# Attention with a top-2 mixture of experts on one core: first stacks written by engines, norms and routing spread over the first units, experts after unit 17, gates by tanh, registers read a slot ahead

## The chip, the cores and the metric

The kernel runs on one core of one Trainium2 chip. The metric is the device time of one execution in microseconds (us). Before the change the median of three runs is 662.34 us (661.56 to 662.95). Durations in this document come from one profiled execution, which took 663.33 us in all, 661.3 us of them inside the profiled span.

## The reference, cut to what matters

```python
x = h                                    # (4, 512, 128): batch, tokens, width; 2048 tokens
xn = (x - mean) / sqrt(var + 1e-5)       # over the width
# attention, 16 heads of 64, no mask
q, k, v = xn @ Wq, xn @ Wk, xn @ Wv      # (4, 512, 16, 64) each
probs = softmax(q k^T / 8)               # per batch and head, 512 x 512
s = layer_norm(xn + (probs v) @ Wo) * gamma + beta
# mixture of experts, 8 experts, inner width 352, each token goes to its best 2
p = softmax(xn @ router^T); w1, w2 = the two largest of p
y = sum over the two: w * down_e( silu(gate_e xn) * up_e xn )
out = x + s * silu(y)
```

All inputs and the output are float32.

## The kernel before, in words

The five engines run hand-written instruction streams, and semaphores join them. The attention is cut into 32 **units**: unit u is a pair of heads (8 pairs) of one batch (4 batches). A unit has four **steps** n = 4u to 4u+3, each for one head (kind A or B) and half of the 512 queries. In a step TensorE multiplies q with k (`scores`, into the PSUM banks called score), VectorE takes the row maxima (`maxima`, tile exp_bias), ScalarE writes the exponentials and their sums (`exps`), VectorE inverts the sums (`inverse`), GpSimd scales the rows (`normalise`), TensorE transposes them into the banks tr (`transposes`), and ScalarE and VectorE copy one bank each to probsT (`copy_probsT`). After four steps TensorE multiplies with v (`attend`), ScalarE copies the product (`copy_attn`), TensorE applies Wo (`out_project`), and VectorE adds it to the running sum (`add_proj`).

q and k of unit u+1 are projected during unit u (`project`), in three passes over high and low parts (hi, lo), because the products run on a rounded type. ScalarE copies the high part (`q_high`, `k_high`), VectorE subtracts it to get the low one (`q_low`, `k_low`), and SyncE moves the four results by twelve DMAs into **stacks**: q_stack holds q_hi over q_lo, k_hi_stack and k_lo_stack hold a copy twice. `scores` reads stacks only. v of unit u+2 is projected in unit u.

Before the loop the kernel norms the tokens of groups 0 to 2 (a group is a batch), splits all weights into hi and lo, projects unit 0 and two chunks of v, and moves unit 0's stacks. Group 3 is normed in unit 0. Routing (router logits, the two best experts, a sort position for each of the 4096 picks) stands on VectorE in units 1 to 4. GpSimd scatters the token rows by position into DRAM in units 4 to 11 (`scatter`, four DMAs a unit), after it has filled that memory with zeros before the loop.

The experts run between units 11 and 12 (`MOE_AT`) in 39 **slots** of 128 rows. In a slot TensorE transposes a tile of rows (`transpose_rows`), multiplies with the gate and up weights (`gate_and_up`), transposes the hidden tile of the slot before (`transpose_hidden`) and multiplies the one before that with the down weights (`down_product`). The expert's number decides which weights are read, so TensorE's sequencer loads it from memory into a register (`expert`, L940), once for the gate and once for the down product of each slot. In units 12 to 19 GpSimd gathers the results (`gather`), and VectorE combines two of them for a token (`combine`). In units 15, 17, 19 and 21 the gate silu(y) of one batch is made: ScalarE an exponential, VectorE a sum and a reciprocal, GpSimd four products and sums (`gates`). The last norms stand in units 16, 19, 26 and at the end (`last_statistics`), and the output in the unit after each (`finish`).

Every engine takes its instructions strictly in the written order. An instruction that waits holds all that stand behind it.

## Time and profile before

| what | value |
|---|---|
| median of three runs | 662.34 us |
| the profiled execution | 663.33 us, of which span 661.3 us |
| TensorE (PE) busy | 582.7 us, 88% |
| VectorE (DVE) busy | 422.6 us, 64% |
| ScalarE (ACT) busy | 372.2 us, 56% |
| GpSimd (POOL) busy | 277.6 us, 42% |
| share of the chain that ended last | PE 70%, DVE 8%, issue 7%, POOL 7%, ACT 3%, DMA 2% |
| mean granted clock of TensorE | 0.956 |

In the profile PE is TensorE and PEld its weight loads, PEq its sequencer, DVE VectorE, ACT ScalarE, POOL GpSimd, SPq the SyncE queue. `L899` is a line of the kernel. A row such as `probs<-score,exp_bias` names what is written and what is read. The time in brackets is how long the engine had been idle, and the name behind the arrow is what released it. The names of tiles can be shared: `down` is also the memory of the f32 tokens and of the gates, `wqkv` that of the gate weights and `up_w` that of the gathered rows. PEclk 1.00 is 2.4 GHz and 0.50 is 1.2 GHz. The modelled ends of matmuls overlap; the distance of two starts is what one costs.

### The profile page before, as it was taken

Reading aid. Unit: us, or ns where it says so; the run is one execution under the profiler, and the core shown is the slowest. Engines: PE = TensorE matmul, PEld = TensorE weight load, DVE = VectorE, ACT = ScalarE, POOL = GpSimd, SP = SyncE. Lnnn points to the kernel's source line nnn. Section 1 sums busy time; section 2 is a strip of 40 time slices with the busy share of each in tenths; the row PEclk is TensorE's granted clock in tenths of the full one; section 3 lists DMA queues with packets and bytes.
Section 4 is the critical chain, followed back from the end, with each engine's and each line's share of the span. In section 5 each row is a group of like instructions: output and inputs, shape, how many; then the busy total and the mean of one; then the engine's idle time right before and its main releaser. Section 6 shows DMA issues by size and latency. Waiting matters only on the chain.

```text
span 661.3 us, 10768 instructions
## 1 busy us (share of the span) xinstructions
PE 582.7 (88%) x3288; PEld 418.1 (63%) x3288; DVE 422.6 (64%) x815; ACT 372.2 (56%) x866; POOL 277.6 (42%) x369
## 2 busy tenths in 40 slices
PE   3379979999999599999999998788699999999993
PEld 2257757777766377766667765466576677777661
DVE  4475888767765133343367796979498567787653
ACT  2265656776766133333377775456366667767650
POOL 5033235666666100000056676853836433433430
PEclk9578999999999699999999999989799999999997
DMA  6754466855544111111144553244444444554500
GB/s 213 200 135 97 96 183 187 220 144 139 139 119 112 41 50 54 51 49 51 34 104 122 144 134 89 80 117 123 96 103 106 97 96 107 123 140 106 117 0 17
DMA packets 51862, 71.64 MB, mean 108 GB/s; under 512 B 8928, under 2 KB 24288, under 8 KB 51680
## 3 DMA queue, kind: packets, MB, share of 16 engines
q1 hardware_dynamic: 49056, 64.13, 38.8%
q0 software_dynamic: 2752, 6.82, 3.8%
q8 instruction: 30, 0.49, 0.3%
q14 instruction: 24, 0.20, 0.1%
HBM read 12.26 MB, written 8.32 MB: 31 GB/s over the span
## 4 chain that ended last, share of the span: by engine, by line
PE 70%; DVE 8%; issue 7%; POOL 7%; ACT 3%; DMA 2%; SPq 1%; POOLq 0%; DVEq 0%; ACTq 0%
PE tr L914 15%; PE misc L925 12%; PE score L955 9%; PE score L899 8%; PE score L900 7%; PE tr L975 4%; PE misc L935 3%; POOL probs L333 3%; DVE exp_bias L669 3%; ACT probs L440 2%; PE misc L963 2%; PE misc L856 2%; PE misc L858 2%; PE misc L857 2%; POOL up_w L354 2%
## 5 line engine op out<-in xcount | busy, mean ns | idle before, releaser
L333 POOL TENSOR_SCALAR probs<-probs,inv_sum 128x512 f32<-128x512 f32 x256 | 175.7, 698 | 303.7 <-DVE inv_sum L676 303.5
L669 DVE TENSOR_REDUCE exp_bias<-score 128x2 f32<-128x1024 f32 x128 | 155.9, 1218 | 71.2 <-PE score L900 70.6
L440 ACT ACTIVATE probs<-score,exp_bias 128x512 f32<-128x512 f32 x256 | 173.2, 686 | 26.7 <-DVE exp_bias L669 24.0
L914 PE MATMUL tr<-ident,probs 128*128 128x128 f32 x1024 | 140.6, 281 | 22.7 <-POOL probs L333 14.4
L914 PEld LDWEIGHTS tr<-ident,probs 128*128 128x128 f32 x1024 | 120.0, 145 | 42.3 <-POOL probs L333 17.6
L899 PE MATMUL score<-k_hi_stack,q_stack 128*128 128x512 f32 x256 | 115.5, 451 | 11.8 <-DMA k_lo_stack<-k_lo 11.0
L925 PE MATMUL misc<-probsT,v 128*64 128x512 f32 x512 | 116.9, 598 | 0.9 <-DVE probsT L686 0.9
L686 DVE COPY probsT<-tr 128x512 f32<-128x512 f32 x128 | 87.6, 685 | 32.6 <-PE tr L914 31.7
L452 ACT ACTIVATE probsT<-tr 128x512 f32<-128x512 f32 x128 | 77.0, 602 | 50.6 <-PE tr L914 47.5
L900 PE MATMUL score<-k_lo_stack,q_stack 128*128 128x512 f32 x256 | 103.5, 404 | 0.0
L899 PEld LDWEIGHTS score<-k_hi_stack,q_stack 128*128 128x128 f32 x256 | 50.0, 196 | 41.7 <-issue 24.1
L925 PEld LDWEIGHTS misc<-probsT,v 128*64 128x64 f32 x512 | 34.1, 136 | 60.9 <-issue 60.9
L900 PEld LDWEIGHTS score<-k_lo_stack,q_stack 128*128 128x128 f32 x256 | 50.3, 197 | 6.1
L440 ACT ACTIVATION_READ_ACCUMULATOR probs<-score,exp_bias 128x1 f32 x256 | 51.9, 203 | 0.0
L711 DVE TENSOR_TENSOR probs<-score,probs 128x352 f32<-128x352 f32 x39 | 20.5, 525 | 47.4 <-PE score L955 47.4
L459 ACT ACTIVATE attnT<-misc 128x512 f32<-128x512 f32 x32 | 19.2, 599 | 53.7 <-PE misc L925 53.7
L419 ACT ACTIVATE q_hi<-misc 128x512 fp32r<-128x512 f32 x32 | 19.2, 599 | 53.7 <-PE misc L858 53.7
L472 ACT ACTIVATE probs<-score 128x352 f32<-128x352 f32 x39 | 18.1, 464 | 55.5 <-PE score L955 55.5
L955 PE MATMUL score<-wqkv,probsT 128*128 x78 | 34.4, 524 | 4.0 <-issue 1.9
L354 POOL DMA_INDIRECT up_w<-results,position_int x32 | 34.0, 1063 | 7.5 <-issue 7.5
L935 PEld LDWEIGHTS misc<-wo,attnT 128*128 128x128 f32 x256 | 33.3, 191 | 4.3 <-issue 1.6
L342 POOL DMA_INDIRECT sorted_rows<-xn,position_int x32 | 32.6, 1020 | 7.5 <-issue 7.5
(134 smaller groups left out, 726.9 us busy)
## 6 DMA issues: line engine op xcount, KB each, us to landing
k_hi_stack<-k_hi SPq DMA_DIRECT2D x128, 128.0 KB
k_lo_stack<-k_lo SPq DMA_DIRECT2D x128, 128.0 KB
q_stack<-q_hi SPq DMA_DIRECT2D x64, 128.0 KB
q_stack<-q_lo SPq DMA_DIRECT2D x64, 128.0 KB
sorted_rows<-rows POOLq DMA_DIRECT2D x4, 640.0 KB, 8.7
rows<-sorted_rows SPq DMA_DIRECT2D x39, 64.0 KB, 1.8
results<-probsT SPq DMA_DIRECT2D x39, 64.0 KB, 1.5
wqkv<-gate_up_in SPq DMA_DIRECT2D x1, 1408.0 KB, 6.7
```

Source lines behind the costliest of these rows:

```text
L333: nc.gpsimd.tensor_scalar(probs[:, kind, it, :], probs[:, kind, it, :], inv_sum[:, kind, it:it + 1], 1.0, ALU.mult, ALU.mult)\
L354: nc.gpsimd.indirect_dma_start(out=gathered[:, t % RING, k, :], out_offset=None, in_=results, in_offset=bass.IndirectOffsetOnAxis(ap=posit ...
L440: nc.scalar.activation(probs[:, kind, it, :], score[:, it, :], ACT.Exp, bias=exp_bias[:, kind, it:it + 1], accum_out=exp_sum[:, kind, it:i ...
L452: nc.scalar.activation(probsT[:, u % 2, kind, :, it * P:(it + 1) * P], tr[0][:].rearrange("p (j i) -> p j i", i=P), ACT.Copy).then_inc(cop ...
L669: nc.vector.tensor_reduce(exp_bias[:, kind, its], score[:, its, :], AX_X, ALU.max, negate=True)\
L686: nc.vector.tensor_copy(probsT[:, u % 2, kind, :, it * P:(it + 1) * P], tr[1][:].rearrange("p (j i) -> p j i", i=P)).then_inc(copied_by_dv ...
L899: nc.tensor.matmul(score[:, it, :], q, k_hi_stack[:, slot, kind, :], start=True, stop=False)
L900: nc.tensor.matmul(score[:, it, :], q, k_lo_stack[:, slot, kind, :], start=False, stop=True)\
L914: last = nc.tensor.transpose(tr[j][:, jt * P:(jt + 1) * P], probs[:, kind, it, jt * P:(jt + 1) * P], ident[:])
L925: last = nc.tensor.matmul(bank[kind * DH:(kind + 1) * DH, :], v[:, u // 2 % V_SLOTS, jt, at + kind * DH:at + (kind + 1) * DH], probsT[:, s ...
L935: last = nc.tensor.matmul(bank[:, it * D:(it + 1) * D], attnT[:, it * P:(it + 1) * P], wo[:, u % PAIRS, :], start=True, stop=True)
L955: nc.tensor.matmul(to[:, 0:INTER], rows_t[:, i % 2, :], weights[:, bass.ds(at, INTER)], start=True, stop=True).then_inc(ready, 1)
```

## The change

- **Unit 0's stacks.** The weights of pair 0 are written twice side by side (`first_w_hi`, `first_w_lo`, per kind), so a projection leaves both copies of a head in one bank. ScalarE and VectorE write the stacks from the banks (`first_high`, `first_q_low`, `first_k_low`), with no DMA. TensorE multiplies the identity 14 and 3 times (`warm_up`). Group 0 is normed in two halves.
- **Norms and weights.** Group g is normed in unit g-1. The weights are split in six parts (`SPLITS`) over the start and units 0 to 3. v of unit u is projected in unit u. On ScalarE `copy_probsT(n - 2)` now stands ahead of `exps(n)`; TensorE's `scores` waits for each exponential by itself.
- **Routing.** Logits come in units 1 to 3, and the rest of the routing on VectorE in units 3 to 9, one piece at the end of each unit. The zeros of the sorted rows are moved by SyncE in units 2 and 3. The scatter runs in units 9 to 16.
- **Experts** run between units 17 and 18. Their first four tiles of rows are loaded at the end of SyncE's unit 17. The register is read once a slot, one slot ahead (`read_expert`). The last down products stand among the scores and projections of unit 18.
- **Gates.** silu(y) = (y/2)(1 + tanh(y/2)), the half in the weights. ScalarE makes the tanh, VectorE one product (`gates`) and, a unit later, that with gamma (`times_gamma`); GpSimd has two operations (`times_beta`, `add_x`) in two places. `finish` is cut into `center` and `finish`. All moved to units 21 to 30 and the end.

The diff, cut to its core:

```diff
-SPLITS = [slice(0, 2), slice(2, PAIRS)]
+SPLITS = [((1, 2), (0, 2)), ((0, 2), (2, 3)), ((2, 4), (0, 3)), ((4, 6), (0, 3)), ((6, 8), (0, 3)), ((0, 1), (0, 2))]
+WARM_UP = 14
-MOE_AT = 12
-SCATTER_FROM = 4
+COUNT_AT = 7
+SCATTER_FROM = 9
+MOE_AT = 18
-STATS_AT = [16, 19, 26]
-FINISH_AT = [u + 1 for u in STATS_AT]
+STATS_AT, CENTER_AT, FINISH_AT = [22, 27, 29], [24, 28, 30], [26, 28, 30]
...
+            def first_high(kind):
+                q_bank, k_bank = first_stack(kind)
+                act.wait_ge(first_ready, 2 * kind + 1)
+                nc.scalar.activation(q_stack[:, 0, kind, :], q_bank[:], ACT.Copy).then_inc(first_hi_ready, 1)
+                act.wait_ge(first_ready, 2 * kind + 2)
+                nc.scalar.activation(k_hi_stack[:, 0, kind, :], k_bank[:], ACT.Copy).then_inc(first_hi_ready, 1)
...
-                exps(n)
-                if u >= 1:
-                    copy_probsT(n - 2)
-                if u + 2 < UNITS and u != 3:
-                    copy_v(u + 2, first_bank(u))
+                    copy_probsT(n - 2)
+                    exps(n)
+                    copy_v(u)
...
-            def gates(b):
-                own = of_group(gate, b)
-                nc.gpsimd.tensor_tensor(own, own, sig, ALU.mult).then_inc(gate_step, 1)
-                nc.gpsimd.tensor_tensor(sig, own, b_all, ALU.mult).then_inc(gate_step, 1)
-                nc.gpsimd.tensor_tensor(own, own, g_all, ALU.mult).then_inc(gate_step, 1)
-                nc.gpsimd.tensor_tensor(of_group(x, b), of_group(x, b), sig, ALU.add).then_inc(gate_ready_for, 1)
+            def times_beta(b):
+                nc.gpsimd.tensor_tensor(sig, of_group(gate, b), beta[:].unsqueeze(1).to_broadcast([P, BT, D]), ALU.mult)\
+                    .then_inc(beta_step, 1)
+            def add_x(b):
+                nc.gpsimd.tensor_tensor(of_group(x, b), of_group(x, b), sig, ALU.add).then_inc(x_ready_for, 1)
...
-            def sigmoid(b):
-                nc.vector.tensor_scalar(sig, sig, 1.0, None, ALU.add).then_inc(sig_step, 1)
-                nc.vector.reciprocal(sig, sig).then_inc(sig_ready, 1)
+            def gates(b):
+                nc.vector.scalar_tensor_tensor(out=own, in0=sig, scalar=1.0, in1=own, op0=ALU.add, op1=ALU.mult).then_inc(silu_step, 1)
+            def times_gamma(b):
+                nc.vector.tensor_tensor(own, own, gamma[:].unsqueeze(1).to_broadcast([P, BT, D]), ALU.mult).then_inc(gate_ready_for, 1)
...
-            def expert(i):
-                return nc.tensor.value_load(expert_int[0:1, i:i + 1], min_val=0, max_val=EXPERTS - 1)
+            def read_expert(i):
+                expert = nc.tensor.value_load(expert_int[0:1, i:i + 1], min_val=0, max_val=EXPERTS - 1)
+                gate_at[i], down_at[i] = expert * INTER, expert * (NC * D)
+                pe.compute_val(gate_at[i])
+                pe.compute_val(down_at[i])
...
                 for i in range(SLOTS):
                     if i + 1 < SLOTS:
+                        read_expert(i + 1)
                         transpose_rows(i + 1)
                     gate_and_up(i)
```

**TensorE at the start.** Before, from its first matmul through the projection of q (bank misc), that of k and the first pass for v (`misc<-w_hi,xT_hi`):

```order
L850 MATMUL tr<-ident,xn 128x128 x4
L856 MATMUL misc<-xT_hi,w_hi 128x512
L857 MATMUL misc<-xT_lo,w_hi 128x512
L858 MATMUL misc<-xT_hi,w_lo 128x512
L856 MATMUL misc<-xT_hi,w_hi 128x512
L857 MATMUL misc<-xT_lo,w_hi 128x512
L858 MATMUL misc<-xT_hi,w_lo 128x512
L850 MATMUL tr<-ident,xn 128x128 x4
L868 MATMUL misc<-w_hi,xT_hi 128x256
```

And in the changed kernel, from its first matmul through three of the four projections (kind A's q and k into misc, kind B's q into tr; kind B's k and then the first scores follow):

```order
L979 MATMUL score<-ident 128x128 x14
L984 MATMUL tr<-ident,xn 128x128 x4
L979 MATMUL score<-ident 128x128 x3
L988 MATMUL misc<-xT_hi,first_w_hi 128x512
L989 MATMUL misc<-xT_lo,first_w_hi 128x512
L990 MATMUL misc<-xT_hi,first_w_lo 128x512
L988 MATMUL misc<-xT_hi,first_w_hi 128x512
L989 MATMUL misc<-xT_lo,first_w_hi 128x512
L990 MATMUL misc<-xT_hi,first_w_lo 128x512
L988 MATMUL tr<-xT_hi,first_w_hi 128x512
L989 MATMUL tr<-xT_lo,first_w_hi 128x512
L990 MATMUL tr<-xT_hi,first_w_lo 128x512
```

The two projections of unit 0 became four, v moved out of the start, and matmuls on the identity stand ahead of it and in it.

**TensorE and its sequencer in a slot of the experts.** Before, from the down product of one slot to the register load for the next down product (`score<-wqkv` is the gate, `score<-up_w` the up product, L963 the transpose of the hidden tile; ISA and REGISTER_ALU are the sequencer's own arithmetic on registers):

```order
L975 MATMUL tr<-down,probsT 128x128
L946 MATMUL misc<-ident,rows 128x128
L940 TENSOR_LOAD expert_int
L940 ISA x2
L950 REGISTER_ALU
L955 ISA
L955 MATMUL score<-wqkv,probsT 128x352
L955 REGISTER_ALU
L955 MATMUL score<-up_w,probsT 128x352
L963 MATMUL misc<-ident,probs 128x128 x2
L963 MATMUL misc<-ident,probs 96x128
L940 TENSOR_LOAD expert_int
```

And now, from the down product of one slot to just ahead of the next:

```order
L1121 MATMUL tr<-down,probsT 128x128
L1087 TENSOR_LOAD expert_int
L1087 ISA x2
L1089 ISA
L1096 MATMUL misc<-ident,rows 128x128
L1103 ISA
L1103 MATMUL score<-wqkv,probsT 128x352
L1103 REGISTER_ALU
L1103 MATMUL score<-up_w,probsT 128x352
L1111 MATMUL misc<-ident,probs 128x128 x2
L1111 MATMUL misc<-ident,probs 96x128
L1121 ISA
```

One load of the register stands in a slot instead of two, and it moved from behind the transpose of the rows (L946, now L1096) to ahead of it.

**GpSimd where the first gate is made.** Before, in units 15 and 16 (the four products and sums are L372 to L377):

```order
L333 TENSOR_SCALAR probs<-probs,inv_sum 128x512 x6
L354 DMA up_w<-results,position_int 128x128 x3
L372 TENSOR_TENSOR down<-down 128x512
L374 TENSOR_TENSOR down<-down,beta 128x512
L375 TENSOR_TENSOR down<-down,gamma 128x512
L377 TENSOR_TENSOR x<-x,down 128x512
L333 TENSOR_SCALAR probs<-probs,inv_sum 128x512 x2
```

Now, in units 21 and 22:

```order
L364 TENSOR_SCALAR probs<-probs,inv_sum 128x512 x6
L385 DMA up_w<-results,position_int 128x128 x3
L401 TENSOR_TENSOR down<-down,beta 128x512
L364 TENSOR_SCALAR probs<-probs,inv_sum 128x512 x2
L385 DMA up_w<-results,position_int 128x128
L364 TENSOR_SCALAR probs<-probs,inv_sum 128x512 x2
L406 TENSOR_TENSOR x<-x,down 128x512
L364 TENSOR_SCALAR probs<-probs,inv_sum 128x512 x4
```

Two of the four operations left GpSimd, and the two that remain stand apart.

## Rows read from the trace of the kernel before

**Rows 1.** Busy time by stretch: length, then each engine, clock, DMA share, GB/s.

```profile
0.00:28.67 28.67, 6.50 (x26) 5.24 (x26) 13.90 (x47) 8.77 (x13) 9.93 (x28) 0.84 0.78 220
28.67:45.21 16.54, 13.11 (x53) 10.35 (x53) 10.82 (x24) 8.81 (x22) 5.10 (x7) 0.71 0.69 167
45.21:184.70 139.49, 134.11 (x788) 97.06 (x786) 99.75 (x187) 91.64 (x220) 72.14 (x95) 0.98 0.57 144
184.70:213.31 28.61, 28.39 (x170) 20.49 (x168) 19.38 (x30) 20.06 (x48) 19.07 (x25) 1.00 0.49 129
213.31:329.15 115.84, 103.30 (x548) 73.83 (x547) 39.91 (x117) 39.14 (x80) 3.02 (x4) 0.96 0.17 47
329.15:514.60 185.45, 164.68 (x925) 117.00 (x925) 142.47 (x239) 113.42 (x268) 116.91 (x138) 0.95 0.44 109
514.60:661.30 146.70, 132.62 (x788) 94.16 (x786) 96.39 (x171) 90.38 (x216) 51.47 (x74) 0.98 0.39 90
```

**Rows 2.** Timeline of the start: start and duration in us, engine, line, idle before.

```profile
4.43 0.87 DVE L541 BATCH_NORM_STATS2 stats<-x 128x6 f32<-128x128 f32 x4 [4.43 <-DMA x<-x_in]
6.07 1.03 POOL L307 TENSOR_TENSOR first_rstd<-var_eps,minus_half 128x4 f32<-128x4 f32 x1 [4.03 <-DVE var_eps L550]
8.47 1.11 DVE L557 TENSOR_SCALAR xn<-x,first_mean_var,first_rstd 128x128 f32<-128x128 f32 x4
12.23 0.79 PE L856 MATMUL misc<-xT_hi,w_hi 128*128 128x512 f32 x1 [1.41 <-DVE xT_lo L563]
13.91 0.60 ACT L419 ACTIVATE q_hi<-misc 128x512 fp32r<-128x512 f32 x1 [2.46 <-PE misc L858]
15.82 0.69 DVE L581 TENSOR_TENSOR k_lo<-misc,k_hi 128x512 fp32r<-128x512 f32 x1 [0.59 <-ACT k_hi L423]
28.67 0.80 PE L899 MATMUL score<-k_hi_stack,q_stack 128*128 128x512 f32 x1 [11.02 <-DMA k_lo_stack<-k_lo]
32.15 0.60 ACT L419 ACTIVATE q_hi<-misc 128x512 fp32r<-128x512 f32 x1 [10.79 <-PE misc L858]
37.76 2.52 SPq L239 DMA_DIRECT2D k_lo_stack<-k_lo  x4
```

**Rows 3.** Timeline of unit 1: the router's logits.

```profile
53.84 3.64 PE L877 MATMUL misc<-router,down 128*128 128x8 f32 x32
```

**Rows 4.** Timeline around the experts: first rows, first and last hidden, scores after.

```profile
220.34 0.45 PE L946 MATMUL misc<-ident,rows 128*128 128x128 f32 x1 [6.96 <-DMA rows<-sorted_rows]
225.13 0.53 DVE L711 TENSOR_TENSOR probs<-score,probs 128x352 f32<-128x352 f32 x1 [3.10 <-PE score L955]
324.90 0.53 DVE L711 TENSOR_TENSOR probs<-score,probs 128x352 f32<-128x352 f32 x1 [1.22 <-PE score L955]
329.15 0.50 PE L899 MATMUL score<-k_hi_stack,q_stack 128*128 128x512 f32 x1 [0.38 <-DVE probsT L718]
```

**Rows 5.** One slot, 241.47 to 244.24: TensorE, and its sequencer's loads (ns, then starts).

```profile
L940 PEldq TENSOR_LOAD <-expert_int x2: 301/305/309, 241.9 to 243.2; - x2
241.47 0.85 PE L955 MATMUL score<-wqkv,probsT 128*128 x2
243.75 0.27 PE L946 MATMUL misc<-ident,rows 128*128 128x128 f32 x1
244.24 0.85 PE L955 MATMUL score<-wqkv,probsT 128*128 x2 [0.22 <-issue]
```

**Rows 6.** Timeline and TensorE's waits (total, times, longest) in units 18 to 21.

```profile
420.97 3.35 DVE L735 RECIPROCAL down<-down 128x512 f32<-128x512 f32 x1
425.31 4.91 DVE L760 SCALAR_TENSOR_TENSOR z_first<-z_first,rstd,x 128x128 f32<-128x128 f32 x4
428.77 1.31 POOL L375 TENSOR_TENSOR down<-down,gamma 128x512 f32<-128x512 f32 x1
655.50 1.14 DVE L760 SCALAR_TENSOR_TENSOR xn<-xn,rstd,x 128x128 f32<-128x128 f32 x4 [0.19 <-POOL rstd L381]
PE misc L868 <- DVE q_lo L577: 5.7, 1, 5.7
```

More of the change, by code:

```diff
@@ new lines, in split_hi, with split_first_hi @@
+                others = slice(max(from_part, 1), to_part)
+                nc.scalar.activation(w_hi[:, first:last, others, :], wqkv[:, first:last, others, :], ACT.Copy)\
+                    .then_inc(w_hi_ready, 1)
+            def split_first_hi():
+                act.wait_ge(wqkv_loaded[0], 16)
+                for kind in (A, B):
+                    for part, scale in ((0, SCALE), (1, 1.0)):
+                        nc.scalar.activation(first_w_hi[:, part, kind], first_weights(part, kind), ACT.Copy, scale=scale)\
+                            .then_inc(first_w_hi_ready, 1)
@@ new lines, in stat_link, with statistics @@
+            def stat_link(instruction):
+                steps[0] += 1
+                instruction.then_inc(stat_step, 1)
+                dve.wait_ge(stat_step, steps[0])
+            def statistics(tiles, part):
+                for t in tiles:
+                    last = nc.vector.bn_stats(stats[:, t % BT, :], x[:, t, :])
+                stat_link(last)
+                for t in tiles:
+                    last = nc.vector.bn_aggr(first_mean_var[:, t // BT, t % BT, :], stats[:, t % BT, :])
+                stat_link(last)
+                own = slice(tiles[0] % BT, tiles[-1] % BT + 1)
+                if part >= 2:
+                    dve.wait_ge(rstd_ready, part)
+                nc.vector.tensor_scalar(var_eps[:, own], first_mean_var[:, tiles[0] // BT, own, 1], 1.0, LN_EPS, ALU.mult, ALU.add)\
+                    .then_inc(var_ready, 1)
@@ new lines, in scale, with group_statistics @@
+            def scale(tiles, part):
+                dve.wait_ge(rstd_ready, part + 1)
+                for t in tiles:
+                    last = nc.vector.tensor_scalar(xn[:, t, :], x[:, t, :], first_mean_var[:, t // BT, t % BT, 0:1],
+                                                   first_rstd[:, t:t + 1], ALU.subtract, ALU.mult)
+                last.then_inc(xn_ready, 1)
+            def group_statistics(g):
+                dve.wait_ge(x_loaded[g], 16)
+                statistics(range(g * BT, (g + 1) * BT), token_part(g) - 1)
@@ L590, in shift_logits, with read_logits @@
+            def read_logits(u):
+                groups = logits_groups(u)
+                dve.wait_ge(logits_ready, u)
+                tiles = slice(groups[0] * BT, (groups[-1] + 1) * BT)
+                count = len(groups) * BT
+                nc.vector.tensor_copy(left[:, tiles, :], second_bank(u)[:, 0:count * EXPERTS].rearrange("p (t e) -> p t e", e=EXPERTS))\
+                    .then_inc(logits_read, 1)
             def shift_logits():
-                logits = second_bank(1)[:, 0:TILES * EXPERTS].rearrange("p (t e) -> p t e", e=EXPERTS)
@@ L871, in project_v, with logits @@
                 last.then_inc(v_ready, 1)
[L873 removed]
+            def logits(u):
+                groups = logits_groups(u)
                 pe.wait_ge(router_loaded, 16)
[L875 to L877 removed]
+                pe.wait_ge(xT_f32_ready, token_part(groups[-1]))
+                for j, t in enumerate(range(groups[0] * BT, (groups[-1] + 1) * BT)):
+                    last = nc.tensor.matmul(second_bank(u)[:, j * EXPERTS:(j + 1) * EXPERTS], xT[:, t * P:(t + 1) * P],
                                             router[:], start=True, stop=True)
```

600 lines of the change are left out of this document (341 added, 259 removed).

## The prediction

> **What bounds the kernel now.** I read the table of stretches first [rows 1]. Its cuts are the starts of units, each unit's first scores. Units 10 and 11, 28.61 us together, are the steady state: 14.30 us a unit, with TensorE busy for 28.39 of them. There TensorE is the bound, and nothing done to another engine shortens a unit. The change leaves a steady unit's matmuls alone, so I hold 14.3 us fixed and ask for each stretch what it costs beyond that.
>
> The start to the first scores takes 28.67 us with TensorE busy for 6.50. Unit 0 takes 16.54. Units 1 to 9 take 139.49, which is 10.8 more than 9 x 14.3. The experts take 115.84. Units 12 to 22 take 185.45, which is 28.1 more than 11 x 14.3. Units 23 to 31 and the tail take 146.70. The places with something to win are the start, the edges and slots of the experts, and units 12 to 22.
>
> Next I read the timeline of the start [rows 2]: scores waited 11.02 us for the last stack DMA, and before that VectorE worked through the statistics of two groups before it scaled the first. Around the experts [rows 4] TensorE waited 6.96 us for the first rows. In a slot [rows 5] its sequencer issued two register loads. In the gate units [rows 6] VectorE and GpSimd hold TensorE, 5.7 us in one wait.
>
> **The start and unit 0.** The change takes the stack DMAs of unit 0 away, and with them the 11.02 us wait. What is late next is the chain norm, transpose, projection, copy, subtraction. Before, projection began at 12.23. The first scaling began at 8.47 because statistics of group 1 stood ahead; scaling took 1.11. Now GpSimd's power runs twice, 2 x 1.03, but from half-statistics, so scaling ends near 7.5 to 8.5 where it ended at 9.6. Projection then begins near 9.1 to 10.6. Kind A needs six passes; the distance from 12.23 to the copy at 13.91 is 1.7 us for three passes at the lower clock, which makes 2.6 to 3.4 us for six, and about 1.4 if the identity matmuls have brought the higher clock. Then come one copy (0.60) and one subtraction (0.69) with their semaphores, 1.6 us. Scores begin between 12.1 and 15.6; I take 13. The v projection that leaves the start was under the DMA wait and gives nothing.
>
> Unit 0 is a chain through VectorE rather than matmul work: 13.11 busy of 16.54, at a mean clock of 0.71. The change adds `first_k_low` (0.69, as k_lo took) and two pieces of weight split to VectorE. I take 16.0, with 14 and 18.5 as bounds. Its stack DMAs for unit 1 start with q_hi about 4.5 us into the unit; before, from q_hi at 32.15 to the end of the last issue at 40.28 was 8.1 us, so these land ahead of unit 1. Unit 1 begins at 29.0 instead of 45.21: 16.2 us less (12 to 18.5).
>
> **Units 1 to 9.** Their 10.8 us over the steady pace are 6.3 of more matmul time (134.11 against 9 x 14.2) and 4.4 of idle time. The matmul part hardly falls: the logits are cut in three but still cost 3.64 us [rows 3], two groups are still transposed, the count is still made. I leave 4.5. Idle time moves. VectorE's steady load is 9.7 us a unit (19.38 for two). Units 1 and 2 now add statistics (0.87 and about 0.5), scaling (1.11), the low tokens (0.69) and in one of them a split of about 1.1, which makes 13 to 14 us of 14.3 in a strict order: VectorE becomes nearly the bound there. The routing pieces in units 3 to 9 stand in VectorE's slack at a unit's end and should cost little. The four zero-filling DMAs go from GpSimd's queue to SyncE's, between the stacks of units 3 and 4 and 5; if they delay a stack, a unit waits a microsecond or two. I leave 4.5 us idle. The stretch is 1.8 us shorter; bounds are 6 shorter and 4 longer.
>
> **The experts.** Their 115.84 us are 11.8 from the start to the first hidden tile (213.31 to 225.13), 38 slots of 2.63 (225.13 to 324.90), and 4.2 from the last hidden tile to the next scores.
>
> The first part waits for rows, because the scatter of the last tokens ended only then. Now it ends in unit 16 and SyncE loads four tiles in unit 17. What is left is the transposes, the first gate and up products and the hidden product, 2.7 us. At the end, three down products and a hidden transpose no longer wait for their copies but stand between scores and projections; 2.3 us remain.
>
> In the slot, the array itself has work from 241.47 to 243.75, 2.28 us, and the transpose of the rows, 0.11 by the distance of small matmuls (3.64 / 32). Up to 0.1 of this may be the refilling after a gap. So the array wants 2.29 to 2.39, and the slots take 2.63. The register loads issue at 241.9 and 243.2, and the gate that needs the second starts at 244.24, a microsecond after it. The sequencer, which pays this microsecond twice a slot, fills the whole slot: it is the bound. One load less gives it 1.7 us a slot against the array's 2.3. I take 2.36, near the array's end; the other end is 2.63, no gain. Together 5.0 + 38 x 2.36 = 94.7: 21.1 us less (11 to 24).
>
> The Trainium skill, Advanced Engine Details and Errata, Sequencer Loop and Engine Queue Depths, says that engine instructions wait in a queue while the sequencer executes control instructions; by it a slot would come to the array's 2.29 and the experts to 92 us. The trace agrees as far as it goes: the first load, issued at 241.9, shows no gap ahead of its product.
>
> **Units 12 to 22.** A gate cost VectorE a reciprocal of 3.35 us and GpSimd four operations of about 1.3 in a row (5.2), with the scaling of the next unit's rows queued behind them [rows 6]. Final steps beside GpSimd took 4.91 us for four that take 1.14 alone. Now VectorE has one product (about 0.7) at a unit's end and one (0.7) in the middle of the next unit, and GpSimd 1.3 in each of two places. The first GpSimd piece stands behind three gathers and just reaches the next `normalise` in time; the product with gamma pushes maxima back by 0.7. I leave 0.8 for each of four gates and 1.4 for the table load behind the experts, 4.6 together: 23.5 less (16 to 26). These costs now fall in units 18 to 28.
>
> The Trainium skill, SBUF, says of the ports that VectorE and GpSimd share that one instruction holds them whole and the other blocks. The 4.91 against 1.14 agrees. By it each of the eight GpSimd pieces that stay could hold VectorE for its whole length, 8 x 1.3 = 10.4 us where I leave 3.2.
>
> **The end.** v of unit 30 is projected in unit 30, 0.7 us more; that of unit 31 fits into idle time. The tail is unchanged.
>
> **The sum.** 16.2 + 1.8 + 21.1 + 23.5 - 0.7 = 61.9 us. 663.33 - 61.9 = 601.4 us for an execution like the profiled one. That one is 1.0 above the median, so I predict 600.5 us.
>
> **Rivals.**
> (1) *The slot keeps its pace.* The load now stands ahead of the transpose of the rows and delays it instead of the gate. For it: the stall is moved, not only halved. Against it: the sequencer's own sum falls below the array's. It gives 38 x 0.27 = 10 us back: 611 us.
> (2) *The gates still hold the units.* Half of the 28.1 stays, since a GpSimd piece stands ahead of `normalise` in two places: 14 instead of 4.6, 610 us.
> (3) *The early units run at VectorE's pace.* Units 0 to 3 carry norms, splits and logits in order, at the lower clock when TensorE waits: 8 us more, 608 us.
> (4) *Slower than before.* ScalarE's `copy_probsT(n - 2)` now stands ahead of `exps(n)` and delays it by 0.6, v's projection and copy must end in the same unit, and every steady unit becomes a chain instead of TensorE's work. To lose 62 us in 31 units this must cost 2.0 us a unit; below that the kernel is still faster. At 2.2 us a unit it gives 601 + 68 = 669 us. Against it: in the steady units [rows 1] ScalarE is busy for 20.06 of 28.61 us and the delay is 0.6.
>
> **Chances.** My forecast 0.66 (591 to 607), the slot 0.10, the gates 0.10, the early units 0.11, slower 0.02, another cause of no difference 0.01. Every bound at its best gives 589, at its worst 629; the range 591 to 617 leaves out about 2 in 10. A difference under 0.2% can't be told from none here. Faster 0.97, same 0.01, slower 0.02.
>
> **What would show it.** First scores near 13 us and released by VectorE; unit 1 near 29. Units 10 to 17 at 14.3 each; if not, rival 4. In the experts one TENSOR_LOAD a slot, first hidden products 2.36 apart, and no wait for rows. In units 21 to 28 no wait of TensorE above 1 us. The prediction is wrong if the steady pace is not 14.3, or if two of the first three rivals hold together.

## The result and the profile after

The changed kernel takes 603.96 us (median of 4 runs, 603.34 to 605.86), the kernel before, timed beside it, 662.64 us (661.56 to 663.17). The ratio is 0.912, with a 95% interval of 0.910 to 0.915. The prediction was 600.5 us with a range of 591 to 617. The profiled execution took 603.88 us, 602.1 of them inside the span; the sum in the prediction was 601.4 for such an execution. Before it was 663.33, so 59.45 us went, where the sum said 61.9.

The total came out 2.5 us from the sum. Its terms did not fit as well: one missed by 16.6 us, and others gave back most of that. The profile of the changed kernel, busy time by stretch (length, then PE, PEld, DVE, ACT, POOL with their counts, granted clock, DMA share, GB/s):

```profile
0.00:28.60 28.60, 20.34 (x98) 16.51 (x99) 19.77 (x55) 15.69 (x39) 9.46 (x31) 0.88 0.59 165
28.60:55.42 26.82, 18.51 (x99) 13.88 (x97) 12.89 (x31) 12.32 (x29) 8.23 (x11) 0.81 0.26 60
55.42:82.47 27.05, 19.51 (x99) 13.79 (x97) 13.72 (x32) 11.11 (x26) 7.03 (x9) 0.81 0.43 108
82.47:182.89 100.42, 99.71 (x604) 72.97 (x603) 83.05 (x160) 71.62 (x173) 39.84 (x57) 1.00 0.69 169
182.89:294.87 111.98, 111.98 (x675) 81.82 (x673) 76.70 (x121) 80.26 (x192) 75.20 (x96) 1.00 0.52 134
294.87:383.93 89.06, 88.41 (x534) 69.50 (x532) 38.95 (x114) 38.55 (x79) 0.00 (x0) 1.00 0.20 54
383.93:602.10 218.17, 207.01 (x1236) 147.79 (x1234) 170.56 (x323) 145.54 (x344) 125.45 (x156) 0.99 0.45 110
```

The stretches are: everything up to unit 1, unit 1, unit 2, units 3 to 9, units 10 to 17, the experts, and units 18 to 31 with the tail. Unit 1 and unit 2 stand out. They take 26.82 and 27.05 us, where a unit of the fifth row takes 14.00. Against the same work before [rows 1]:

| stretch | before, us | after, us | difference | predicted |
|---|---|---|---|---|
| start and unit 0 | 45.21 | 28.60 | -16.6 | -16.2 |
| units 1 to 9 | 139.49 | 154.29 | +14.8 | -1.8 |
| units 10 and 11 | 28.61 | 28.00 | -0.6 | 0 |
| experts | 115.84 | 89.06 | -26.8 | -21.1 |
| units 12 to 31 and the tail | 332.15 | 302.15 | -30.0 | -22.8 |
| span | 661.30 | 602.10 | -59.2 | -61.9 |

(After, the last row is 83.98 of units 12 to 17 and 218.17 from the end of the experts. Outside the span lie 2.03 us before and 1.78 after.)

From the page of the changed kernel, its slices first. One slice is 15.05 us, and the second to the sixth digit of the granted clock show the place at a glance:

```profile
PE   8558689999999999999999999999999999999993
PEclk9788789999999999999999999999999999999997
L1059 PE MATMUL tr<-ident,probs 128*128 128x128 f32 x1024 | 137.9, 277 | 1.0 <-POOL probs L364 0.7
L1059 PEld LDWEIGHTS tr<-ident,probs 128*128 128x128 f32 x1024 | 120.2, 144 | 14.9 <-POOL probs L364 5.6
sorted_rows<-rows SPq DMA_DIRECT2D x4, 640.0 KB, 5.2
```

From the start of unit 3 on TensorE is busy nearly all the time, and none of its waits is above 0.9 us. The transposes of the probabilities (L1059) show 1.0 us of waiting in the whole execution, and the weight loads that go with them 14.9.

**The start.** The first projection of unit 0 and its first scores in the timeline (start, duration, engine, line):

```profile
6.20 0.66 DVE L618 TENSOR_SCALAR xn<-x,first_mean_var,first_rstd 128x128 f32<-128x128 f32 x2 [0.33 <-POOL first_rstd L342]
8.32 0.50 PE L988 MATMUL misc<-xT_hi,first_w_hi 128*128 128x512 f32 x1 [0.30 <-DVE xT_lo L631]
11.43 0.50 PE L1045 MATMUL score<-k_hi_stack,q_stack 128*128 128x512 f32 x1
```

These answer to 12.23 and 28.67 before [rows 2]. The 11.02 us wait for a stack's DMA is gone, and the scores start without a wait.

**Unit 1.** What holds TensorE, in order of time:

```profile
36.77 0.69 DVE L780 COPY probsT<-tr 128x512 f32<-128x512 f32 x1 [1.37 <-PE tr L1059]
37.38 0.86 DVE L604 BATCH_NORM_STATS2 stats<-x 128x6 f32<-128x128 f32 x4
38.69 0.17 DVE L612 TENSOR_SCALAR var_eps<-first_mean_var 128x4 f32<-128x4 f32 x1
40.28 1.36 POOL L364 TENSOR_SCALAR probs<-probs,inv_sum 128x512 f32<-128x512 f32 x2 [4.55 <-DVE inv_sum L770]
41.60 1.02 POOL L346 TENSOR_TENSOR first_rstd<-var_eps,minus_half 128x4 f32<-128x4 f32 x1
42.66 1.12 DVE L618 TENSOR_SCALAR xn<-x,first_mean_var,first_rstd 128x128 f32<-128x128 f32 x4 [2.47 <-POOL first_rstd L346]
43.92 1.09 PE L984 MATMUL misc<-ident,xn 128*128 128x128 f32 x4 [6.26 <-DVE xn L618]
```

This is a chain over three engines inside one unit. The statistics start at 37.38, since the copy of step n-1 stands ahead of them on VectorE. They end at 38.86, but the power is written behind `normalise(n + 1)` on GpSimd and starts only at 41.60. The scaling needs the power, the transposes of the tokens need the scaling, and on TensorE these stand ahead of `transposes(n)` and of everything later. TensorE stands still for 6.26 us with work of its own queued behind. The list of waits from 17 to 45 us has it in one row (total, times, longest), with a second wait of the same kind, 4.7 us, in unit 0:

```profile
PE misc L984 <- DVE xn L618: 11.0, 2, 6.3
```

### The profile page after: what moved, and what is told of

The parts are those of the page before. It is cut to its first block, busy times and chain, and to the rows that moved or that the text cites. A ratio compares the mean times of both kernels' runs of the same rounds, so it can differ in the third digit from the quotient of the medians.

```text
span 602.1 us, 10719 instructions
## 1 busy us (share of the span) xinstructions
PE 565.5 (94%) x3328; PEld 416.3 (69%) x3328; DVE 415.6 (69%) x833; ACT 375.1 (62%) x881; POOL 265.2 (44%) x358
## 3 DMA queue, kind: packets, MB, share of 16 engines
HBM read 12.26 MB, written 8.32 MB: 34 GB/s over the span
## 4 chain that ended last, share of the span: by engine, by line
PE 84%; DVE 8%; issue 4%; ACT 2%; POOL 1%; POOLq 0%; DVEq 0%
PE misc L1070 18%; PE tr L1059 16%; PE score L1045 10%; PE score L1046 9%; PE score L1103 8%; PE tr L1121 4%; PE misc L1080 4%; DVE exp_bias L763 3%; PE misc L988 2%; PE misc L990 2%; PE misc L989 2%; PE misc L1111 2%; ACT probs L493 1%; PE misc L1010 1%; PE misc L1012 1%
## 5 line engine op out<-in xcount | busy, mean ns | idle before, releaser
L1059 PE MATMUL tr<-ident,probs 128*128 128x128 f32 x1024 | 137.9, 277 | 1.0 <-POOL probs L364 0.7
L1059 PEld LDWEIGHTS tr<-ident,probs 128*128 128x128 f32 x1024 | 120.2, 144 | 14.9 <-POOL probs L364 5.6
L1070 PE MATMUL misc<-probsT,v 128*64 128x512 f32 x512 | 118.6, 605 | 5.8 <-issue 4.2
L1045 PE MATMUL score<-k_hi_stack,q_stack 128*128 128x512 f32 x256 | 113.8, 445 | 0.0
L1046 PE MATMUL score<-k_lo_stack,q_stack 128*128 128x512 f32 x256 | 102.2, 399 | 0.0
L770 DVE RECIPROCAL inv_sum<-exp_sum 128x2 f32<-128x2 f32 x128 | 20.5, 160 | 44.3 <-ACT probs L493 44.3
```

What stands on the lines that cost most here:

```text
L1045: nc.tensor.matmul(score[:, it, :], q, k_hi_stack[:, slot, kind, :], start=True, stop=False)
L1046: nc.tensor.matmul(score[:, it, :], q, k_lo_stack[:, slot, kind, :], start=False, stop=True)\
L1059: last = nc.tensor.transpose(tr[j][:, jt * P:(jt + 1) * P], probs[:, kind, it, jt * P:(jt + 1) * P], ident[:])
L1070: last = nc.tensor.matmul(bank[kind * DH:(kind + 1) * DH, :], v[:, u // 2 % V_SLOTS, jt, at + kind * DH:at + (kind + 1) * DH], probsT[:, s ...
```

## The experiments

All timed runs of the kernel before beside them lie between 661.25 and 665.23 us. "Unit" times below are distances between the copies `q_hi` of neighbouring units, where nothing else is said. This copy stands some 2 us behind the unit's first scores. By this measure units 0, 1 and 2 of the changed kernel take 15.78, 26.40 and 27.04 us, where the cuts at the scores give 17.17, 26.82 and 27.05. Unit 1 varies from one kernel to the next even where nothing in it was edited: e_gate_exp, e_load_behind and e_gates_pool have 25.64, 25.77 and 27.49 us there.

**e_norm: the norms prepared a unit earlier.** The statistics and the power of batch g stand a unit ahead of its scaling, the scaling right behind `copy_probsT(n - 1)`, and the tokens' transposes behind `transposes(n)` instead of ahead of it. Batch 1, which is normed in unit 0, has no earlier unit; its statistics, power and scaling stand earlier within unit 0 (these lines are left out below).

```diff
 # VectorE
                 if u in (1, 2):
-                    group_statistics(u + 1)
+                    scale_group(u + 1)
...
+                if u in (0, 1):
+                    group_statistics(u + 2)
 # GpSimd, behind normalise(n + 3)
+                if u in (0, 1):
+                    first_rstd_of(u + 2)
 # TensorE, unit u in 1 and 2
-                transpose_tokens(...)
                 transposes(n)
+                transpose_tokens(...)
```

> The changed kernel (603.96 us), where the norms of groups 1 to 3 are taken out of TensorE's way: statistics and the power of group g stand a unit earlier, the scaling stands right behind copy_probsT(n - 1), and TensorE transposes the tokens behind transposes(n). Theory A (units 1 and 2 took 26.8 and 27.1 us instead of about 15 because TensorE waits in order for tokens that wait for GpSimd's power behind normalise, and everything behind the wait then runs as a chain at the lower clock): units 1 and 2 fall to 15 to 17 us, unit 0 by 1 to 3, the median to 579 to 586 us. Rival B (VectorE's work of 13 to 14 us in those units sets them, as the prediction had it): units 1 and 2 keep more than 22 us, since the same work stands there, and the median stays above 594 us.

Measured: 589.21 us (586.62 to 589.98), ratio to before 0.887 (0.884 to 0.890), so 14.7 us faster than the changed kernel. Units 1 and 2 take 20.38 and 20.75 us, unit 0 13.76 instead of 15.78. The direction is theory A's and the rival's 594 is passed, but the units are 3 to 6 us longer than theory A said, and the time is 3 us above its window. The timeline of unit 1 shows what is left:

```profile
41.83 0.62 ACT L458 ACTIVATE down<-misc 128x512 f32<-128x512 f32 x1
42.55 5.35 PE L1071 MATMUL misc<-probsT,v 128*64 128x512 f32 x16 [2.14 <-issue]
```

TensorE still waits 2.14 us ahead of `attend`, for the float32 copy of the tokens at 41.83, which ScalarE takes only behind the exponentials of step n+3. And the matmuls behind the wait take 5.35 us. In e_norm2, next, the same sixteen take 3.65.

**e_norm2: these copies earlier too.** Beside e_norm's edits, in units 1 and 2:

```diff
 # ScalarE
                 copy_probsT(n)
+                    tokens_hi(token_part(u), ...)
                 exps(n + 2)
-                    tokens_hi(token_part(u), ...)
+                    tokens_f32(token_part(u), ...)
                 copy_probsT(n + 1)
                 exps(n + 3)
-                    tokens_f32(token_part(u), ...)
 # VectorE
                 copy_probsT(n)
+                    tokens_lo(token_part(u), ...)
                 maxima(n + 3)
                 inverse(n + 2)
-                    tokens_lo(token_part(u), ...)
```

> The kernel after with the norms of batches 2 and 3 prepared a unit earlier, as in e_norm, and in units 1 and 2 the three copies of the transposed tokens taken earlier too: xT_hi ahead of exps(n+2) on ScalarE, xT_lo ahead of maxima(n+3) on VectorE, xT in float32 ahead of copy_probsT(n+1) on ScalarE. Theory A (in units 1 and 2 TensorE's order is stopped by the norm's chain, and what was left in e_norm is its wait of 2.14 us ahead of the attend matmuls and these matmuls at the lower clock): the wait goes, the two units fall from 20.4 and 20.8 us to 17 to 18.5 us, the time from 589.2 to 583 to 587 us. Rival B (units 1 and 2 are bound by VectorE's and ScalarE's own work, which is not changed here): both units stay above 20 us and the time stays within 588 to 591 us.

Measured: 582.30 us (582.19 to 584.31), ratio to before 0.879 (0.876 to 0.883). This is the fastest kernel here, 21.7 us below the changed one and just under theory A's 583. Units 1 and 2 take 16.46 and 17.35 us. The stretches of the two units, cut at their first scores, and the matmuls with v (`attend`) of unit 1:

```profile
25.71:43.51 17.80, 16.03 (x98) 11.15 (x96) 13.99 (x39) 12.29 (x29) 7.86 (x12) 1.00 0.46 116
43.51:60.86 17.35, 15.56 (x99) 11.63 (x97) 12.39 (x23) 11.01 (x26) 6.54 (x9) 1.00 0.67 168
39.93 3.65 PE L1076 MATMUL misc<-probsT,v 128*64 128x512 f32 x16
```

Against the row 28.60:55.42 above, unit 1 is 9.0 us shorter, and unit 2 is 9.7 shorter than the row 55.42:82.47. In the two together TensorE's idle time went from 15.9 to 3.6 us, and its busy time fell from 38.0 to 31.6 for the same number of matmuls (x195 in both kernels), while the granted clock went from 0.81 to 1.00. e_norm stands between: 6.6 us idle, 35.2 busy, a clock of 0.92. The remaining 2.9 us of the gain fall into unit 0. VectorE's busy time in unit 1 rose from 12.89 to 13.99 us while the unit became 9 us shorter, so it had not set the 26.82. At 17.80 us a unit it is closer: TensorE's longest wait there, 1.2 us, is one for VectorE's `w_lo`.

**e_no_warm: without the matmuls on the identity at the start.**

```diff
-            warm_up(WARM_UP)
...
-            warm_up(3)
```

> The kernel after without the matmuls that keep TensorE busy before the first tokens and between these and the first projection. Theory A (they raise the clock in time for the first projection and the first scores): the first scores start at 12.5 to 14.5 us instead of 11.43 us, and the kernel takes 1 to 3 us more. Rival B (the first scores wait for the copies on ScalarE and VectorE, not for TensorE): they start within 0.5 us of 11.43 us, and the time changes by less than 0.8 us.

Measured: 608.28 us (606.84 to 608.68), ratio 0.917 (0.913 to 0.920): 4.3 us slower than the changed kernel, more than either theory said. The executions of the two kernels do not overlap. The first projection and the first scores:

```profile
8.94 0.80 PE L988 MATMUL misc<-xT_hi,first_w_hi 128*128 128x512 f32 x1 [0.93 <-DVE xT_lo L631]
9.54 0.63 PE L989 MATMUL misc<-xT_lo,first_w_hi 128*128 128x512 f32 x1
9.96 0.63 PE L990 MATMUL misc<-xT_hi,first_w_lo 128*128 128x512 f32 x1
14.23 0.61 PE L1045 MATMUL score<-k_hi_stack,q_stack 128*128 128x512 f32 x1
```

A pass follows the last at 0.42 us (9.54 to 9.96), where in the changed kernel it is 0.23 (8.66 to 8.89). The scores start at 14.23, 2.8 later, in theory A's window. The row of this stretch, busy times by engine and then the granted clock, reads:

```profile
0.00:14.23 14.23, 6.64 (x16) 4.73 (x17) 6.85 (x25) 5.69 (x14) 3.91 (x23) 1.00 0.57 185
```

For the changed kernel up to its first scores it reads:

```profile
0.00:11.43 11.43, 9.52 (x51) 8.34 (x51) 6.44 (x25) 5.62 (x15) 3.94 (x23) 1.00 0.72 230
```

TensorE stood idle until 6.56 in the first of these, and yet the clock column says 1.00 in both; it is the distance of the passes that tells. The start is worth 2.8 us in these two executions. Most of the rest came in unit 1, 28.10 us instead of 26.40, and this can't be put down to the warm start: e_two_loads, which keeps the matmuls on the identity and has its first scores at 11.36, takes 28.08 us there as well. In that kernel unit 1 has 19.9 us of matmul time and 8.6 of idle time, where the changed kernel has 18.5 and 8.3. Why the same unit comes out longer or shorter stays open.

**e_exps_first: the exponentials first again.** In the changed kernel ScalarE copies the transposed probabilities of step n-2 and then makes the exponentials of step n; this puts the order of the kernel before back.

```diff
-                    copy_probsT(n - 2)
                     exps(n)
+                    copy_probsT(n - 2)
                     copy_v(u)
```

> The changed kernel with one swap undone: in units 1 to 31 ScalarE writes exps(n) ahead of copy_probsT(n - 2) again. Theory A (the steady unit fell from 14.30 to 14.00 us because transposes(n - 1) no longer waits 0.28 us for ScalarE's copy): steady units go back to 14.3, and the median rises by 7 to 9 us to 611 to 613. Rival B (the finer waits of scores, or inverse(n + 3) standing earlier, made the 0.3): steady units stay at 14.0 to 14.1 and the median within 2 us of 604.

Measured: 611.53 us (610.69 to 614.16), ratio 0.923 (0.920 to 0.927), 7.6 us slower than the changed kernel. Steady units take 14.30 us, as before, instead of 14.00. The mechanism stands in the timeline of one steady unit of this kernel, the copy on ScalarE, the last pass of v's projection, and the transposes of step n-1 behind it:

```profile
202.93 0.61 ACT L505 ACTIVATE probsT<-tr 128x512 f32<-128x512 f32 x1
203.29 0.28 PE L1012 MATMUL misc<-w_hi,xT_lo 128*128 128x256 f32 x1
203.65 0.86 PEld L1059 LDWEIGHTS tr<-ident,probs 128*128 128x128 f32 x8 [0.28 <-issue]
203.68 1.07 PE L1059 MATMUL tr<-ident,probs 128*128 128x128 f32 x8
```

The transposes write into the bank that the copy reads, so they wait until 203.54. A gap of 0.28 us shows on the weight loads, and the matmuls follow at 0.39 us behind the last pass instead of 0.12. In the changed kernel the copy comes 1.3 us earlier, 3.15 us behind the unit's first scores instead of 4.46, and nothing waits:

```profile
200.04 0.59 ACT L505 ACTIVATE probsT<-tr 128x512 f32<-128x512 f32 x1
201.72 0.28 PE L1012 MATMUL misc<-w_hi,xT_lo 128*128 128x256 f32 x1
201.84 1.03 PE L1059 MATMUL tr<-ident,probs 128*128 128x128 f32 x8
```

**b_copy_first: the same exchange in the kernel before, the other way round.**

```diff
-                exps(n)
                 if u >= 1:
                     copy_probsT(n - 2)
+                exps(n)
```

> The kernel before with one pair of calls on ScalarE exchanged: in every unit but the first, the copy of the transposed probabilities of step n-2 stands ahead of the exponentials of step n. Theory A (this order alone takes 0.3 us from a steady unit, as putting it back did in the other direction): steady units of 14.00 instead of 14.30 us, the kernel from 662.7 to 653 to 658 us. Rival B (the 0.3 us needs the changed order of v's projection too): steady units stay at 14.25 to 14.35 us and the time within 2 us of the kernel before.

Measured: 655.68 us (654.99 to 656.70), ratio 0.989 (0.987 to 0.991), with steady units of 14.00 us. The exchange alone takes the 0.3 us away; nothing of the rest of the change is needed. The steady unit of the kernel before was not bound by TensorE's matmuls, although its row says 28.39 of 28.61 busy [rows 1]: this kernel runs the same matmuls in 28.0.

**e_two_loads: two register loads a slot again.** The expert's number is loaded ahead of the gate and once more ahead of the down product.

```diff
             def gate_and_up(i):
+                read_expert(i, gate=True)
...
             def down_product(i):
+                read_expert(i, gate=False)
...
-                        read_expert(i + 1)
                         transpose_rows(i + 1)
```

> The changed kernel with the register loads as they were: one ahead of each gate product and one ahead of each down product, 78 in all. Theory A (the sequencer, at about 1.0 us a load, is the bound of a slot with two): hidden products stand 2.6 apart again instead of 2.295, the median rises by 11 to 14 us to 615 to 618. Rival B (the slot got faster because rows come earlier and the clock holds): the slot stays below 2.4 and the median rises by less than 4 us.

Measured: 619.13 us (617.26 to 619.87), ratio 0.933 (0.930 to 0.936), 15.2 us slower than the changed kernel and 1 us above theory A's window. The unit with the experts takes 13.3 us more, unit 1 another 1.7. The first and last products of the hidden tile in this kernel:

```profile
300.06 0.53 DVE L805 TENSOR_TENSOR probs<-score,probs 128x352 f32<-128x352 f32 x1 [2.02 <-PE score L1104]
398.30 0.52 DVE L805 TENSOR_TENSOR probs<-score,probs 128x352 f32<-128x352 f32 x1 [1.17 <-PE score L1104]
```

38 slots in 98.24 us are 2.585 a slot. In the changed kernel the same rows stand at:

```profile
297.45 0.53 DVE L805 TENSOR_TENSOR probs<-score,probs 128x352 f32<-128x352 f32 x1 [1.16 <-ACT probs L525]
383.21 0.53 DVE L805 TENSOR_TENSOR probs<-score,probs 128x352 f32<-128x352 f32 x1 [0.89 <-PE score L1103]
```

which is 2.257. Both means take in a short first slot (1.30 and 1.11 us). In the middle the slots of the changed kernel follow at 2.29 to 2.30. The second load, with its register arithmetic, is what set the slot before.

**e_load_behind: one load, but not ahead.** The single load stands right in front of the gate product of its own slot.

```diff
-                        read_expert(i + 1)
                         transpose_rows(i + 1)
+                    read_expert(i)
                     gate_and_up(i)
```

> The changed kernel with one register load a slot, but not ahead: it stands behind transpose_rows(i + 1), right in front of gate_and_up(i) that needs it. Theory A (only the sequencer's sum counts, since it runs ahead of the array): the slot stays at 2.295 to 2.35, the median within 2 us of 604. Rival B (the place counts: a load right in front of its use stops the array as the gap ahead of the gate before did): the slot is 2.45 to 2.63 and the median 6 to 13 us higher.

Measured: 603.91 us (603.08 to 604.94), ratio 0.911 (0.909 to 0.914), 2.259 a slot (296.55 to 382.38): the same as the changed kernel. How many loads a slot has decides; that the load is issued a slot ahead is worth nothing here.

**b_moe18: the kernel before with its experts moved.**

```diff
-MOE_AT = 12
+MOE_AT = 18
-STATS_AT = [16, 19, 26]
+STATS_AT = [22, 26, 28]
```

> The kernel before, changed in one thing: its experts stand between units 17 and 18 instead of between 11 and 12, the last norms' statistics moved behind them (units 22, 26 and 28), and the rows are scattered in the same early units as before. Theory A (6.96 us of the 11.8 us at the experts' start were a wait for the rows' transfers, which started too late; what sets a slot is not touched): the wait goes, the stretch of the experts shrinks by 7 to 9 us, and the kernel goes from 662.6 to 653 to 656 us. Rival B (the gates or the last norms are crowded by the later experts, or the rows are late for another reason): the gain is under 4 us, 658 us or more.

Measured: 652.13 us (651.28 to 654.77), ratio 0.983 (0.980 to 0.987), 1 us below theory A's window. The unit with the experts takes 121.13 us instead of 130.14, so the stretch gives 9.0. TensorE no longer waits for rows at its start, which makes some 7.5 of it. The slots come to 2.588 instead of 2.626, which makes 1.4, and their end stays as it was. Of the changed kernel's 26.8 us, then, 9.0 come with the place and 38 x (2.585 - 2.257) = 12.5 with the loads. No run takes the remaining 5.3 apart; by the rows, 3.5 of them are the end (4.25 to 0.72 us from the last hidden tile to the next scores), and the rest lies in the first part.

The units behind the experts exceed the steady pace by 25.3 us together, where it was 28.1, so gates and norms did not suffer from their new neighbours. One early unit took 21.36 us instead of 19.01 in the profiled execution, the slowest of the four; why, I did not follow up.

**e_gates_pool: all three products of a gate on GpSimd.**

```diff
 # GpSimd, behind the product with beta
+                nc.gpsimd.tensor_tensor(own, own, gamma..., ALU.mult)
+                nc.gpsimd.tensor_tensor(x, x, sig, ALU.add)
 # GpSimd, behind normalise(n + 1)
-                    add_x(GATES_AT.index(u - 1))
 # VectorE
-                    times_gamma(GATES_AT.index(u - 1))
```

> The kernel after with all three products of each output gate (by beta, by gamma, plus x) on GpSimd, one behind the other at the start of the unit behind a gate unit, so that VectorE keeps only its fused operation there and GpSimd has some 2.6 us more ahead of normalise(n). Theory A (a steady unit goes round the loop maxima, exponentials, normalise, transposes, with little slack on GpSimd at the unit's start): the unit behind each of the four gates grows from 14.5 us to 15.5 to 17 us, the kernel from 604.0 to 608 to 614 us. Rival B (GpSimd has slack there, and the 0.5 us of a gate unit is VectorE's product by gamma): the gate units fall to 14.0 us and the kernel by 1 to 2 us.

Measured: 608.31 us (606.05 to 609.41), ratio 0.916 (0.912 to 0.920). The gate units take 16.07, 16.09, 15.22 and 14.00 us. The sum over 14.00 is 5.4 us, against 1.9 in the changed kernel (14.50, 14.50, 14.46, 14.46). Theory A's 15.5 to 17 us hold for the first two, and the third lies just below. The first three have gathers ahead of the gate's row, and TensorE's transposes wait 3.2 us in all for `normalise` in the gate units. The fourth has no gathers ahead and takes the 2.6 us more of GpSimd without cost; it comes to 14.00, as rival B said for all, so the 0.46 us that this unit costs in the changed kernel goes away with VectorE's product with gamma and the later place of `add_x`; the two were moved together. The median is at the lower edge of theory A's window; some 1 us of the profiled execution's difference is unit 1 (27.49).

**e_gate_exp: the sigmoid by exponential, sum and reciprocal again.**

```diff
-                nc.scalar.activation(sig, gate, ACT.Tanh)
+                nc.scalar.activation(sig, gate, ACT.Exp, scale=-2.0)
...
+                nc.vector.tensor_scalar(sig, sig, 1.0, None, ALU.add)
+                nc.vector.reciprocal(sig, sig)
```

> The kernel after with the sigmoid of each output gate made as in the kernel before (ScalarE an exponential, VectorE a sum and a reciprocal), but in after's units and with the products divided between VectorE and GpSimd as in after. It adds to VectorE some 4.0 us in each of four units. Theory A (in the kernel before both the reciprocal on VectorE and the row of operations on GpSimd held the gate units, so that tanh carries a part of the gain of its own): each gate unit grows from 14.5 us to 16.5 to 18.5 us, the kernel from 604.0 to 612 to 620 us. Rival B (VectorE has room for 4 us in these units, and the gain came from GpSimd's shorter row alone): the gate units stay below 15.5 us and the kernel below 608 us.

Measured: 617.88 us (616.75 to 619.38), ratio 0.932 (0.930 to 0.934). The gate units take 18.23, 17.22, 17.16 and 18.42 us, which is theory A. TensorE's waits from 445 to 560 us are all in one row:

```profile
PE misc L1014 <- DVE q_lo L664: 9.6, 4, 2.5
```

The sum and the reciprocal fall at a unit's end, and the next unit's `q_lo` and `k_lo` queue behind them. Tanh in place of exponential, sum and reciprocal is worth 13.9 us in the changed kernel.

## Why the prediction was right in total and wrong inside

**First scores and unit 0: the sum held, its two parts missed in opposite directions.** Unit 1 began at 28.60 where I took 29.0. But the first scores stood at 11.43 where I took 13, outside my bounds of 12.1 to 15.6, and unit 0 took 17.17 where I took 16.0. I gave the six passes 2.6 to 3.4 us at the lower clock and 1.4 with the higher one, and chose near the lower. With the warm-up they took 1.5 (8.32 to the first pass of kind B at 9.82), and they began at 8.32 where I had 9.1 to 10.6. e_no_warm shows the other case, with scores at 14.23. In unit 0 TensorE waited 4.7 us for the tokens' scaling, which is the chain of the next paragraph.

**Units 1 to 9: the step that failed.** I wrote that the idle time would move and left 4.5 us; that VectorE, with 13 to 14 of 14.3 us of work, would be nearly the bound; and as rival (3) that the early units run at VectorE's pace, 8 us more. Both add up one engine's busy time. What decided was neither. VectorE's busy time in unit 1 is 12.89 us of 26.82. The price was the length of a chain that crosses VectorE, GpSimd, VectorE and TensorE inside one unit, each time behind another instruction in written order, and ends at an instruction that TensorE had ahead of its own steps. The stretch took 154.29 instead of 137.7 us, 16.6 more. The failing term is the idle time of 4.5: it was 8.3 in unit 1 and 7.5 in unit 2 alone. The matmul part failed too: TensorE was busy for 18.5 + 19.5 + 99.7 us where the forecast comes to 132.3 (9 x 14.2 + 4.5), though each steady unit in it was 0.3 shorter. In units 1 and 2, where the granted clock is 0.81, e_norm2 has 6.4 us less of it at 1.00. e_norm2 takes 21.7 us off, 18.7 of them in these two units, by moving a few instructions on each engine, without removing any, which shows the cause. I could have seen it: all parts of the chain were known from the rows of the start [rows 2] (0.87, about 0.5, 1.03, 1.11), and their order from the diff.

Units 3 to 9 did what the forecast asked: 15.07 us in unit 3, 15.4 in the unit with the count, 14.0 in the others. The routing pieces spread over them cost nearly nothing. The zero-filling DMAs on SyncE's queue take 5.2 us to landing, and no wait of TensorE from unit 3 on is one for a stack.

**The steady unit: held fixed at 14.3, was 14.00.** "TensorE is the bound, and nothing done to another engine shortens a unit" was wrong. The wait of 0.28 us for a copy was in good part hidden in the busy time: the ends of matmuls are modelled, so the row shows 28.39 busy of 28.61, where b_copy_first needs 28.00. I had seen the exchange on ScalarE and made a rival of it with the wrong sign (4). It took 0.3 us from each steady unit. Taken back it costs 7.6 us, and given to the kernel before it brings some 7.9 of 663.6. I had written that the prediction is wrong if the steady pace is not 14.3. By that sign it was: the pace is 14.00, in my favour, and the range held all the same.

**The experts: right in mechanism, gain under-sized by 5.7 us.** First part 2.58 (297.45 less 294.87) for 2.7. Slot 2.257 for 2.36, 3.9 us over 38 slots. End 0.72 (383.93 less 383.21) for 2.3; a part of that came back behind it, since unit 18 takes 3.2 more than a steady one by its scores (17.16), where I had left 1.4 for the table load, which is 1.28 us long. Rival (1), the slot keeps its pace, fell: e_load_behind and e_two_loads separate the number of loads from their place. The Trainium skill, Advanced Engine Details and Errata, Sequencer Loop, says that further engine instructions can be read and queued while the sequencer executes a control instruction. By it the prediction had the slot at the array's 2.29; with one load the slots in the middle of the stretch follow at 2.29 (340.53 to 342.82 for the transposes of the rows), so the trace agrees, and I was too careful in going above the array's own sum.

**The gates: held.** The 28.1 us fell to 5.1 where I left 4.6. The four gates took 0.5 each where I left 0.8, and unit 18 behind the experts 3.2 where I left 1.4. No wait of TensorE in units 21 to 28 is above 1 us, as forecast. Rival (2) fell. The rest of the -30.0 in this stretch is 19 units x 0.3 us and 1.1 in the last unit and the tail.

The Trainium skill, SBUF — State Buffer, says of the ports that VectorE and GpSimd share that one instruction holds them whole. The prediction's estimate by it was 10.4 us for eight GpSimd pieces; the four units lost 1.9. Beside these pieces VectorE mostly reads PSUM banks, and its copies (0.68) and row maxima (1.21) took what they take elsewhere. One small operation in SBUF (L849) took 0.62 us, from 529.62, beside the product with beta, which ran from 528.92 for 1.29 us; at 459.08 and 595.30 it took 0.17. That one instruction agrees with the page, at a price of half a microsecond.

**The sum.** -16.6 + 14.8 - 0.6 - 26.8 - 30.0 = -59.2 us. Against the forecast, 16.6 us lost in units 1 to 9 were paid by 0.6 + 5.7 + 7.2 of gains I had not counted, and by 0.4 at the start. Most of the 7.2 is the 0.3 us of each steady unit, which I had held fixed. The number was near because errors of opposite sign met, and that was luck.

## What to carry to other kernels

When work is moved into a stage of a hand-ordered pipeline, don't add it to an engine's busy time only. Follow it as a chain from engine to engine, write at each hop what stands ahead of it, and look whether its last link stands ahead of the bottleneck's own work; then put each link a stage earlier than it is needed. And read a bottleneck's small gaps on its weight loads as well as on its matmuls before calling a stage bound by it: 0.3 us in more than 20 units was worth 7.6 us, more than the warm start and nearly as much as the new place of the experts.

## What I had not expected of the hardware

- A TensorE that the profile shows busy for 28.39 of 28.61 us (99%) still had 0.6 us of waiting in it, 0.4 of them counted as busy: the same matmuls ran in 28.00.
- Without matmuls ahead of it, the first projection ran its passes 0.42 us apart instead of 0.23, though the granted clock up to the first scores is listed as 1.00 in both kernels.
- A wait costs twice. In units 1 and 2, 12.3 us more of idle time came with 6.4 us more of matmul time for the same matmuls (busy 38.0 instead of 31.6, granted clock 0.81 instead of 1.00).
- A register load from memory on TensorE's sequencer limits a stage of short matmuls: with 78 loads a slot takes 2.585 us on average, with 39 it takes 2.257, whether the load is issued a slot ahead or right in front of its product.
